# The 42 dummy products at the head of TensorE's queue, on a 32 by 32 tile of the array instead of all of it

## The chip, the cores and the metric

One Trainium2 chip, all 8 cores, two dies of four. The batch of 32 is split over the cores, 4 entries each, and every core runs the same program on its own entries. The metric is the time on the device of the slowest core, in microseconds, as the median over the runs.

## What is computed

Two cross-attention blocks follow each other. In both, `ctx` is (32, 64, 256) and `x` is (32, 64, 256). Cut to what matters:

```python
# block 0: latents = x, keys and values from ctx and x together, 16 heads of 16
h = concatenate([ctx, x], axis=1)
q = latents @ q_w + q_b
k, v = split(h @ kv_w + kv_b)
attn = softmax(where(mask, q @ k.T / 16, -inf))
a = attn @ v @ out_w + out_b + latents
out = rmsnorm(a, postnorm_w)
x1 = gelu(out @ mlp_w1 + mlp_b1) @ mlp_w2 + mlp_b2 + latents

# block 1: 8 heads of 64, channels first, positions 256
xn = (x1 - mean) * rsqrt(var + 1e-5) * gamma + beta      # over all of one entry
q = Wq @ xn + bq
k, v = split(Wkv @ ctx + bkv)
att = softmax(q.T @ k / 8)
result = x1 + Wo @ (att @ v) + bo
```

## The kernel before, in words

The whole kernel is one straight program of named steps. The table `ORDER` writes out by hand, for each engine, in which order its steps run. A second table, `BANKS`, writes out which step's result uses which of PSUM's eight banks, one after the other. A step waits for the steps whose results it reads and for the last reader of its bank. SyncE issues twelve loads, in the order h0, h1, sm, wq, msk, wv, ctx, l1w, w2, w1, xq, wo2, and at the end two stores.

TensorE's order begins like this:

- The **dummies**, lines 399 to 402: TensorE waits until VectorE has zeroed `warm` (line 612), and then multiplies zeros by zeros `WARM` = 42 times, from bf16 `warm` into bank 7. Nothing reads the result. `K` and all that follows stands behind them in TensorE's queue.
- **K** and **Q** (`K.1.0 K.0.0 K.0.1 Q.0 Q.1 K.1.1`): the keys and queries of block 0, float32 products of 128x128 with 512 or 256 columns, each recorded as two. They need h0, h1 and wq. In the trace they write `bank` from `hk`, or from `hk,wq`.
- **s.0** and **s.1**: the scores of the first and the second pair of entries, each in two halves (`s.0.0`, `s.0.1`). A group begins with four products of a single row each that bring the mask in (`mrow,onesb`), and goes on with 16 products of 32 rows, four of them side by side in the four row groups of the array (`kT,QD`).
- **V.0** (`wvi,hk`) and **WS** (`l1w` and `small,l1w`), between s.0 and s.1: WS folds block 1's value and output weights together. It is 8 products of 64 rows with 64 columns and then 8 products of 64 rows with one column.
- Then the transposes of the first softmax (`t0`, line 456), more values, the MLP, and from about 50 us on block 1 with its scores `S`, transposes `t` (line 581) and `PV`.

All products go through the helper `mm`, whose line is 391, so most of TensorE's rows carry L391, and they are told apart by their tiles.

Of the kernel before, what the change touches and what calls it, by code (L numbers as in the profile page):

```python
# [224 lines left out]
def build(nc, h0_d, h1_d, sm_d, msk_d, wq_d, wv_d, ctx_d, l1w_d, xq_d, wo2_d, w1_d, w2_d, out_d):  # L225
    with ExitStack() as es:
        def sb(name, shape, dt=F32):
            return es.enter_context(nc.sbuf_tensor(name, shape, dt))
# [4 lines left out]
        bank = [es.enter_context(nc.psum_tensor(f"bank{i}", [128, 512], F32)) for i in range(8)]  # L233
# [22 lines left out]
        onesb, warm = sb("onesb", [128, 128], BF16), sb("warm", [128, 2], BF16)  # L256
# [53 lines left out]
        def steps_of(engine):  # L310
            return order[engine]
# [75 lines left out]
        def _(e):  # L387
            w = Waits(e, covers)

            def mm(out, lhsT, rhs, start, stop):  # L390
                return e.matmul(out, lhsT, rhs, start=start, stop=stop, skip_group_check=True)  # L391
# [6 lines left out]

            w.wait_ge(warm_init, 1)
            for _ in range(WARM):  # L400
                zeros = warm[:, 0:1].to_broadcast([128, 128])
                mm(bank[7][:, 0:128], zeros, zeros, True, True)
            for name, *key in steps_of("PE"):
                if name == "K":
                    m, kt = key
# [632 lines left out]
```

## Time and profile before

| | us |
|---|---|
| three runs | 118.90, 118.51, 118.89 |
| median | 118.89 |
| the profiled execution, device time | 118.78 |
| span of its slowest core (core 5), first to last instruction | 116.6 |
| spans of the eight cores | 114.7 to 116.6 |
| TensorE busy on core 5 | 112.3 |

The profile is of one execution and shows the slowest core unless another is named. A span leaves out some 2 us before the first and after the last instruction. The clock column (PEclk) gives TensorE's granted clock as a share of full speed: 1.00 is the 2.4 GHz level, 0.50 the 1.2 GHz level. Matmuls are pipelined: a record's duration is from its start to its modelled end, so records overlap, and how fast products follow each other is read from their starts.

### The profile page before, as it was taken

To read this page: it belongs to the slowest core of one execution; us is meant where nothing else is said; L and a number is where in the kernel's file an instruction comes from. 1 tells how busy PE (TensorE), PEld (TensorE's weight loads), DVE (VectorE), ACT (ScalarE), POOL (GpSimd) and SP (SyncE) were. 2 spreads that over 40 slices of the span, in tenths; PEclk is the share of its full clock that TensorE was granted. 3 is DMA by queue.
4 is the path that set the end of the run, shared out by engine and by line. 5 is a ranking of instruction groups with operands and counts; after the bars stand their busy time and mean duration, and the time that the engine had idled before them with its cause. 6 is when DMAs were issued, how large, how long until landed. Compare 5 with 4: busy or idle time off the path is not lost.

```text
span 116.6 us, 2394 instructions; the slowest of 8 cores (114.7 to 116.6 us)
## 1 busy us (share of the span) xinstructions
PE 112.3 (96%) x902; PEld 86.4 (74%) x902; DVE 79.0 (68%) x172; ACT 75.1 (64%) x267; POOL 41.6 (36%) x46
## 2 busy tenths in 40 slices
PE   6979999999999999999999999999999999999990
PEld 6836789855853998996687976769786869859750
DVE  0056677795597880325987999896995888899401
ACT  0036397938897527058989799795889388881600
POOL 1000015359520110010006896295660583398000
PEclk9999875788888888888888888888888888888887
DMA  1999999300000000000000000000000000001001
GB/s 44 285 262 313 328 320 305 136 0 6 0 3 0 6 0 0 0 0 0 0 6 0 0 0 3 6 0 0 0 0 6 0 0 0 6 0 45 0 0 45
DMA packets 1890, 6.19 MB, mean 53 GB/s; under 512 B 340, under 2 KB 600, under 8 KB 1624
## 3 DMA queue, kind: packets, MB, share of 16 engines
q1 hardware_dynamic: 1880, 6.05, 16.6%
q8 instruction: 7, 0.11, 0.4%
q14 instruction: 3, 0.02, 0.1%
HBM read 5.79 MB, written 0.26 MB: 52 GB/s over the span
## 4 chain that ended last, share of the span: by engine, by line
PE 87%; DMA 5%; POOL 3%; DVE 1%; SPq 1%; issue 0%
PE bank L391 68%; PE bank L581 14%; DMA wq<-in_wq 5%; PE bank L456 4%; POOL probs L949 3%; SPq L358 1%; PE bank L482 1%; DVE nm L763 1%; DVE y L788 0%; DVE X L687 0%; SPq L367 0%; DVE rs L770 0%
## 5 line engine op out<-in xcount | busy, mean ns | idle before, releaser
L949 POOL TENSOR_TENSOR probs<-probs,rs 128x512 f32<-128x512 f32 x27 | 29.5, 1115 | 23.8 <-DVE rs L770 23.6
L898 ACT ACTIVATE probs<-bank,nm 128x256 f32<-128x256 f32 x64 | 29.5, 485 | 5.1 <-DVE nm L763 4.2
L763 DVE TENSOR_REDUCE nm<-bank 128x2 f32<-128x512 f32 x32 | 20.8, 680 | 4.0 <-PE bank L391 3.9
L581 PE MATMUL bank<-wvi,probs 128*128 128x128 f32 x128 | 18.9, 309 | 0.0
L391 PE MATMUL bank<-probsT,Vp 128*64 128x256 f32 x128 | 18.4, 442 | 0.0
L581 PEld LDWEIGHTS bank<-wvi,probs 128*128 128x128 f32 x128 | 16.5, 157 | 1.9 <-DVE probs L775 0.6
L391 PEld LDWEIGHTS bank<-probsT,Vp 128*64 128x64 f32 x128 | 9.7, 155 | 6.5 <-issue 1.2
L898 ACT ACTIVATION_READ_ACCUMULATOR probs<-bank,nm 128x1 f32 x64 | 13.9, 217 | 0.0
L925 POOL TENSOR_TENSOR probs<-probs,rs 128x512 f32<-128x512 f32 x6 | 6.2, 1039 | 20.8 <-DVE rs L660 20.8
L906 ACT COPY probsT<-bank 128x512 f32<-128x512 f32 x16 | 8.9, 590 | 6.3 <-PE bank L581 6.3
L820 ACT ACTIVATE probs<-bank,nm 128x128 f32<-128x128 f32 x32 | 11.2, 393 | 2.6 <-DVE nm L654 2.6
L782 DVE COPY probsT<-bank 128x512 f32<-128x512 f32 x16 | 10.5, 681 | 2.4 <-PE bank L581 2.4
L391 PE MATMUL bank<-k1h,q1h 64*128 64x256 f32 x64 | 10.6, 330 | 0.0
L391 PE MATMUL bank<-k1l,q1h 64*128 64x256 f32 x64 | 9.7, 301 | 0.0
L391 PE MATMUL bank<-k1h,q1l 64*128 64x256 f32 x64 | 9.7, 301 | 0.0
L391 PE MATMUL bank<-ynT,w 128*128 128x128 f32 x64 | 9.4, 310 | 0.0
L863 ACT ACTIVATE hm<-bank,small 128x128 f32<-128x128 f32 x16 | 4.6, 371 | 7.3 <-PE bank L391 7.2
L391 PEld LDWEIGHTS bank<-ynT,w 128*128 128x128 f32 x64 | 9.0, 223 | 0.2 <-DVE Vp L759 0.2
L391 PE MATMUL bank<-w,hm 128*128 128x256 f32 x32 | 9.2, 444 | 0.0
L391 PEld LDWEIGHTS bank<-k1h,q1h 64*128 64x128 f32 x64 | 6.9, 215 | 2.5 <-DVE probsT L782 1.6
L391 PEld LDWEIGHTS bank<-w,hm 128*128 128x128 f32 x32 | 6.8, 221 | 1.6 <-issue 0.4
L820 ACT ACTIVATION_READ_ACCUMULATOR probs<-bank,nm 128x1 f32 x32 | 7.5, 233 | 0.0
(98 smaller groups left out, 175.9 us busy)
## 6 DMA issues: line engine op xcount, KB each, us to landing
w<-in_w SPq DMA_DIRECT2D x2, 1024.0 KB, 13.6
hk<-in_h SPq DMA_DIRECT2D x2, 384.0 KB, 4.4
l1w<-in_l1w SPq DMA_DIRECT2D x1, 640.0 KB, 9.3
wo<-in_wo SPq DMA_DIRECT2D x1, 576.0 KB, 16.1
CX<-in_ctx SPq DMA_DIRECT2D x1, 512.0 KB, 6.9
xq<-in_xq SPq DMA_DIRECT2D x1, 512.0 KB, 15.4
wvi<-in_wv SPq DMA_DIRECT2D x1, 320.0 KB, 5.9
wq<-in_wq SPq DMA_DIRECT2D x1, 256.0 KB, 6.0
```

What stands on the lines that cost most here:

```text
L358: e.dma_start(hk[kt][:, :], (h0_d, h1_d)[kt][:, :]).then_inc(loads[name], 16)
L391: return e.matmul(out, lhsT, rhs, start=start, stop=stop, skip_group_check=True)
L456: t = e.transpose(pb[:, j * 128:(j + 1) * 128], E0[c][:, r, j, :], ident)
L581: t = e.transpose(pb[:, a:a + 128], probs[:, ring(i, j), qh, kh * 128:(kh + 1) * 128], ident)
L763: e.tensor_reduce(nm1[:, ring(i, j), :], bank[place["S", i, j]][:, :].rearrange("p (q t) -> p q t", q=2), AX.X, ALU.max, negate=True).then ...
L782: e.tensor_copy(probsT[:, ring(i, j), :, :], bank[place["t1", i, j]][:, :].rearrange("p (k q) -> p k q", k=2)).then_inc(dve_steps, 1)
L820: t = e.activation(E0[c][:, r, j, :], bank[place["s", c, r]][:, j * 128:(j + 1) * 128], ACT.Exp, bias=nm0[:, c, k:k + 1], scale=1.0, accum ...
L863: t = e.activation(hm[:, m, u * 128:(u + 1) * 128], bank[place["W1", u, k]][:, i * 128:(i + 1) * 128], ACT.Gelu_apprx_tanh, bias=sm("b1")[ ...
L898: t = e.activation(probs[:, k, qh, :], bank[place["S", i, j]][:, qh * 256:(qh + 1) * 256], ACT.Exp, bias=nm1[:, k, qh:qh + 1], scale=1.0, ...
L906: e.copy(probsT[:, ring(i, j), :, :], bank[place["t1", i, j]][:, :].rearrange("p (k q) -> p k q", k=2)).then_inc(act_steps, 1)
L925: e.tensor_tensor(E0[c][:, r, :, :], E0[c][:, r, :, :], rs0[:, c, 4 * r:4 * r + 4].unsqueeze(2).to_broadcast([128, 4, 128]), ALU.mult).the ...
L949: e.tensor_tensor(probs[:, k, :, :], probs[:, k, :, :], rs1[:, k, :].unsqueeze(2).to_broadcast([128, 2, 256]), ALU.mult).then_inc(pool_ste ...
```

## The change

The dummies' stationary operand becomes 32 rows by 32 columns, their moving operand 32 rows by 128 columns, and their output 32 partitions by 128 columns of the same bank. Their number, their place, their data type and what they wait for stay. Every line below moves down by one.

```diff
             w.wait_ge(warm_init, 1)
             for _ in range(WARM):
-                zeros = warm[:, 0:1].to_broadcast([128, 128])
-                mm(bank[7][:, 0:128], zeros, zeros, True, True)
+
+                mm(bank[7][0:32, 0:128], warm[0:32, 0:1].to_broadcast([32, 32]), warm[0:32, 0:1].to_broadcast([32, 128]),
+                   True, True)
             for name, *key in steps_of("PE"):
```

## Rows read from the trace of the kernel before

**Rows 1.** The page: span, TensorE's busy time, busy tenths in 40 slices.

```profile
span 116.6 us, 2394 instructions; the slowest of 8 cores (114.7 to 116.6 us)
...
PE 112.3 (96%) x902; PEld 86.4 (74%) x902; DVE 79.0 (68%) x172; ACT 75.1 (64%) x267; POOL 41.6 (36%) x46
...
PE   6979999999999999999999999999999999999990
```

**Rows 2.** The page: the chain that ended last, by engine.

```profile
PE 87%; DMA 5%; POOL 3%; DVE 1%; SPq 1%; issue 0%
```

**Rows 3.** Second mask group, cores 1, 6, 0, 2, 5: start us, us, operation, count.

```profile
16.50 0.31 PE L391 MATMUL bank<-mrow,onesb 1*128 1x256 bf16 x4
...
17.08 0.31 PE L391 MATMUL bank<-mrow,onesb 1*128 1x256 bf16 x4
...
17.71 0.31 PE L391 MATMUL bank<-mrow,onesb 1*128 1x256 bf16 x4
...
16.75 0.31 PE L391 MATMUL bank<-mrow,onesb 1*128 1x256 bf16 x4
...
17.14 0.31 PE L391 MATMUL bank<-mrow,onesb 1*128 1x256 bf16 x4
```

**Rows 4.** Spans and mean granted clock of these cores.

```profile
core 0: 115.9 us, clock 0.829
core 1: 114.7 us, clock 0.830
core 2: 116.4 us, clock 0.819
...
core 5: 116.6 us, clock 0.820
core 6: 115.5 us, clock 0.829
```

**Rows 5.** Opening in order of time: core 0, then core 5, then core 3.

```profile
0.91 4.66 PE L391 MATMUL bank<-warm 128*128 128x128 bf16 x42 [0.91 <-DVE warm L612]
5.37 3.37 PE L391 MATMUL bank<-hk 128*128 128x512 f32 x6
...
0.91 3.88 PE L391 MATMUL bank<-warm 128*128 128x128 bf16 x42 [0.91 <-DVE warm L612]
4.63 2.79 PE L391 MATMUL bank<-hk 128*128 128x512 f32 x6
...
4.60 1.93 PE L391 MATMUL bank<-hk 128*128 128x512 f32 x4
```

**Rows 6.** Stretches of core 5: length, PE busy (records), PEclk, DMA share, GB/s.

```profile
8.00:12.00 4.00, 3.83 (x34) 0.95 1.03 315
12.00:16.00 4.00, 4.00 (x40) 0.81 0.99 321
...
13.90:17.30 3.40, 3.40 (x45) 0.81 0.99 325
17.40:20.70 3.30, 3.30 (x44) 0.50 0.95 311
```

**Rows 7.** Core 5 in order of time, from Q to the 1-column products.

```profile
8.09 1.99 PE L391 MATMUL bank<-hk,wq 128*128 128x256 f32 x8 [0.67 <-DMA wq<-in_wq]
...
11.01 1.64 PE L391 MATMUL bank<-kT,QD 32*128 32x128 f32 x32
...
14.90 1.30 PE L391 MATMUL bank<-l1w 64*128 64x64 f32 x16
16.02 1.19 PE L391 MATMUL bank<-small,l1w 64*128 64x1 f32 x16
```

**Rows 8.** The same stretch of core 1.

```profile
13.90:17.30 3.40, 3.40 (x59) 0.81 0.97 314
```

**Rows 9.** Core 5, instructions on `warm`: count, min/median/max ns.

```profile
L391 PEld LDWEIGHTS bank<-warm x42: 98/152/152, 0.9 to 4.5; 128*128 128x128 bf16 x42
L391 PE MATMUL bank<-warm x42: 219/314/314, 0.9 to 4.6; 128*128 128x128 bf16 x42
```

## The prediction

> **What bounds the kernel now.** I read the page's busy times and slices first, then the chain of waits, then the opening of the program in order of time on several cores, because the edit touches nothing but the opening. TensorE is busy for 112.3 us of the 116.6 us span, and its digit is 9 in 37 of the 40 slices [rows 1]. The chain that ended last is 87% TensorE [rows 2]. So work that TensorE does later at the start should end later by as much, unless something else was already late. Comparing cores shows that it does. The second group of mask products starts at 16.50 us on core 1, 17.08 us on core 6 and 17.71 us on core 0, and those cores end at 114.7, 115.5 and 115.9 us: 98.2 to 98.4 us remain on all three [rows 3, 4]. Every microsecond lost before 16 us is lost at the end.
>
> The second thing that sets the end is TensorE's clock. The 42 dummies show its first rise, which the clock column does not (it stands at full from the span's start). On core 0 they last from 0.91 us until the first real product at 5.37 us: 4.46 us / 42 = 106 ns for 128 columns, the pace of the 1.2 GHz level. On core 5 the first real product starts at 4.63 us, 0.74 us earlier [rows 5]. At double pace the time saved equals the time spent at that pace, so core 5 was at 2.4 GHz from 4.63 - 0.74 = 3.9 us. Core 0 rose later: its six records of the first real products take 3.37 us against 2.79 on core 5, 0.58 us more, so 1.16 us of them ran at half speed, and it rose at 5.37 + 1.16 = 6.5 us. The clock thus came up 3.0 us (core 5) to 5.6 us (core 0) after the engine's first product at 0.91 us.
>
> The clock also falls again. On core 5 it stands at 0.50, the 1.2 GHz level, from 17.4 to 20.7 us. From 13.9 to 17.3 us, before it fell, TensorE was busy the whole time by the profile [rows 6]. Part of that time went to 64-row products of 64 columns and to 64-row products of a single column [rows 7]. Core 1 did the same work and kept 0.81 [rows 8]. The price is seen in the ends: core 2 starts the mask products at 16.75 us and ends at 116.4, 99.7 us later, and core 5 starts at 17.14 and ends at 116.6, 99.5 us later, against 98.2 without the fall [rows 3, 4]. That is 1.3 to 1.5 us. So the slowest core is one with a late start, a low stretch, or both.
>
> **The change part by part.** It adds no instruction, moves none and changes no wait: 42 products stay 42, at the head of TensorE's queue, each with one weight load. Only the tile goes from 128 rows and 128 columns of the array to 32 and 32; the moving operand keeps 128 columns.
>
> Term 1, the dummies themselves. Streaming 128 columns takes 106 ns at the low level [rows 5], whatever the tile. The weight load shrinks from 128 to 32 columns, but it was hidden beside the streaming (98 to 152 ns each, overlapped) [rows 9]. So they cost the same at the same clock: 0 us. From below: were they much faster, the first real product could still not start before its load lands; the earliest start is 4.60 us on core 3 [rows 5], which would give core 5 nothing and core 0 0.77 us. From above: if load and product of one small tile no longer overlapped, each would cost up to the 314 ns from start to end of one dummy [rows 9], and 42 x 314 = 13.2 us would put the first real product at 14 us. The nearest row for small tiles is the mask group's 32-row products, 32 records in 1.64 us, 51 ns each with a load apiece [rows 7]. They overlap, so I take 0.
>
> Term 2, what the dummies earn. They were there before the real work, and the clock rose on core 5 while they ran. The trace has no small tile working alone, so whether it still earns the rise has to be bounded. One end is that it does, and the cost is 0. The other is that one sixteenth of the array counts for next to nothing. I take the second, because of rows 6 and 7: the fall came after a stretch in which the engine was issuing all the time but used half the rows for 64-column products and hardly any columns after that. Being occupied did not hold the clock up.
>
> The sum for that end, on core 5: all 42 dummies run at the low level, so real work starts at 5.37 us, as on core 0 [rows 5]. The rise then has to be earned by the real products, 3.0 to 5.6 us after they start: at 8.4 to 11.0 us. With eight cores at different points of that spread and the slowest one counting, I take 11.0. Before, core 5 did 11.0 - 4.63 = 6.37 us less the 0.67 us wait for the weights of Q [rows 7] = 5.70 us of full-speed work by then. After the change it does (11.0 - 5.37) / 2 = 2.82 us. Missing are 2.88 us, made up at 2.88 us if the clock is full afterwards, or at 2.88 / 0.81 = 3.6 us if it is at 0.81, where it stands from 12 us on [rows 6]. With a rise at 8.4 us it is 3.10 - 1.52 = 1.58 us missing, and 1.6 to 2.0 us late. The 0.67 us wait disappears, since the weights have landed by then, and it is already subtracted. I take 3.0 us. The low stretch of 17.4 us should stay for some core: the same weak products then run 3 us later.
>
> The profiled execution took 118.78 us, with its 116.6 us span, and the median of the three runs is 118.89, so no correction is due. 118.78 + 3.0 = 121.8 us.
>
> **The rivals.**
> - *A small tile earns the clock as a full one does.* Then nothing changes: the same 42 x 106 ns at the low level, the same rise, 118.8 us. For it: the dummies multiply zeros and raised the clock anyway [rows 5], so it isn't the arithmetic that counts. Against it: rows 6 and 7. The Trainium skill (TensorE: Matmul & The Clock Gate, "What's actually happening") has the gate set by how busy the engine has recently been, which would make this rival the outcome, 118.8 us. The trace speaks for it with the dummies of zeros and against it with the fall on core 5 after a fully busy stretch.
> - *The opening draws less and the 0.81 level comes later.* This is the rival on the other side. The clock goes from full to 0.81 between 8 and 16 us [rows 6]. If small dummies still raise the clock, and the step to 0.81 is put off by what they no longer draw, each microsecond gained is worth 0.19 us. If all 3.9 us of the dummies counted, that is 0.7 us, or 118.1 us. It decides from 3.1 us of delay on (0.6 us of gain). Against it: the dummies' data are zeros.
> - *Load and product of one tile stop overlapping.* At the 150 ns of a weight load beyond the 106 ns of streaming, the dummies end at 0.91 + 42 x 0.256 = 11.7 us. That is 7 us late and about 126 us. Against it: the mask products [rows 7].
> - *The change doesn't reach the hardware as written*, and the tile is still 128 wide: 118.8 us. I hold this at 1 in 100 and count it with the first rival.
>
> **How the numbers follow.** My forecast has 0.63. The first rival has 0.29, of which 0.02 may be measured on either side. The later 0.81 has 0.05, and the lost overlap 0.03. A measurement of this kernel can tell about 0.5%, 0.6 us, from no change. Slower: 0.63 + 0.03 + 0.01 = 0.67. Same: 0.27. Faster: 0.05 + 0.01 = 0.06. The forecast's own range is 118.78 + 1.6 = 120.4 us (rise at 8.4 us, made up at full clock) to 118.78 + 3.6 = 122.4 us (rise at 11.0 us, made up at 0.81). To leave out no more than 2 in 10, the range must reach the first rival. Runs of this kernel lie up to 0.4 us apart, so I start that much below 118.78 and end 0.2 us above 122.4: 118.4 to 122.6 us.
>
> **What would show it.** In the changed profile the dummies should last about 4.6 us on every core, as now on core 0, and the first real product should start at 5.4 us everywhere. If I am right, the six records after it take over 4 us instead of 2.79, and the second mask group starts near 20 us on core 5 instead of 17.14, with some 98 to 100 us left from there. If the dummies on any core finish before 5.3 us, the small tile does earn the rise and my forecast is wrong. If they take over 5 us, the overlap is lost. If the time is right but the second mask group is no later, the loss came from further low stretches and the reason is wrong.

## The result, and the profile after

The changed kernel takes 106.87 us (three runs, 106.66 to 106.93) against 118.89 before (118.51 to 118.90). The ratio is 0.900, interval 0.895 to 0.904. I had predicted 121.8 us, and slower. In the profiled execution all eight cores got faster, by 10 to 13 us each, and not only the slowest. The page of the changed kernel answers [rows 1, 2]:

```profile
span 104.8 us, 2394 instructions; the slowest of 8 cores (103.2 to 104.8 us)
...
PE 99.8 (95%) x902; PEld 76.0 (73%) x902; DVE 78.6 (75%) x172; ACT 74.2 (71%) x267; POOL 41.5 (40%) x46
...
PEclk9999999999999999999999999999999999999999
...
PE 76%; ACT 12%; DVE 9%; issue 1%
```

The third line is the news. The granted clock has no slice below 9. The same line of the kernel before stood at 0.81 (the digit 8) to the end, but for the low stretch:

```profile
PEclk9999875788888888888888888888888888888887
```

The view of the cores, answering [rows 4], says the same for each of them:

```profile
core 0: 104.6 us, clock 1.000
core 1: 104.8 us, clock 1.000
core 2: 103.2 us, clock 1.000
```

The opening on core 5, answering [rows 5, 7, 3], then the first real products, Q and the second mask group of core 1, and the second mask group of core 2 (start us, us, operation, count):

```profile
0.91 4.66 PE L391 MATMUL bank<-warm 32*32 32x128 bf16 x42 [0.91 <-DVE warm L613]
5.50 5.03 PE L391 MATMUL bank<-hk 128*128 128x512 f32 x6
10.36 1.89 PE L391 MATMUL bank<-hk,wq 128*128 128x256 f32 x8
12.09 1.02 PE L391 MATMUL bank<-hk 128*128 128x512 f32 x2
...
18.53 0.29 PE L391 MATMUL bank<-mrow,onesb 1*128 1x256 bf16 x4
...
5.50 5.49 PE L391 MATMUL bank<-hk 128*128 128x512 f32 x6
10.78 2.17 PE L391 MATMUL bank<-hk,wq 128*128 128x256 f32 x8
...
19.23 0.29 PE L391 MATMUL bank<-mrow,onesb 1*128 1x256 bf16 x4
...
17.66 0.29 PE L391 MATMUL bank<-mrow,onesb 1*128 1x256 bf16 x4
```

The first signs of the forecast are there. The dummies take 4.66 us, real work starts at 5.50 us, and its first six records take 5.03 us against 2.79. They are 2.24 us longer, so 4.48 us of them ran at the 1.2 GHz level, and core 5 rose at 5.50 + 4.48 = 10.0 us. Core 2's six records take 4.16 us in the same view, so it rose at 8.2 us. The later signs are not: the second mask group starts 1.4 us later than before on core 5, at 18.53 us, where I had put it near 20, and then 104.1 - 18.53 = 85.6 us remain in place of 99.5, where I had put 98 to 100. The dummies themselves, answering [rows 9]:

```profile
L391 PEld LDWEIGHTS bank<-warm x42: 97/145/145, 0.9 to 5.2; 32*32 32x32 bf16 x42
L391 PE MATMUL bank<-warm x42: 284/309/309, 0.9 to 5.3; 32*32 32x128 bf16 x42
```

The clock, answering [rows 6, 8], as three stretches of core 5 and one of core 1. The clock column does not show the first rise, so it stands at 1.00 here even before 10.0 us:

```profile
8.00:12.00 4.00, 4.00 (x12) 1.00 1.02 307
12.00:16.00 4.00, 3.80 (x46) 1.00 0.99 316
17.40:20.70 3.30, 3.28 (x67) 1.00 0.94 325
...
17.40:20.70 3.30, 3.28 (x71) 1.00 0.97 318
```

Neither the step to 0.81 nor the low stretch at 17.4 us is left.

The step to 0.81 is a matter of chance for each pair of neighbouring cores (0 and 1, 2 and 3, 4 and 5, 6 and 7), and one pair is enough for the time of the slowest core. So pairs at 0.81 are counted below as well, over all executions of a kernel.

### The profile page after: what moved, and what is told of

It is laid out like the page before. It is cut to its first block, busy times and chain, and to the rows that moved or that the text cites. A ratio compares the mean times of both kernels' runs of the same rounds, so it can differ in the third digit from the quotient of the medians.

```text
span 104.8 us, 2394 instructions; the slowest of 8 cores (103.2 to 104.8 us)
## 1 busy us (share of the span) xinstructions
PE 99.8 (95%) x902; PEld 76.0 (73%) x902; DVE 78.6 (75%) x172; ACT 74.2 (71%) x267; POOL 41.5 (40%) x46
## 4 chain that ended last, share of the span: by engine, by line
PE 76%; ACT 12%; DVE 9%; issue 1%
PE bank L391 63%; PE bank L582 12%; ACT probs L821 11%; DVE nm L764 3%; DVE probs L665 2%; DVE probs L776 1%; DVE nm L655 1%; ACT kT L800 1%; PE bank L457 1%; PE bank L483 1%; DVE probsT L783 1%; ACT Vp L890 1%; DVE y L789 0%; DVE X L688 0%; DVE st L693 0%
## 5 line engine op out<-in xcount | busy, mean ns | idle before, releaser
L582 PE MATMUL bank<-wvi,probs 128*128 128x128 f32 x128 | 16.3, 277 | 0.5 <-ACT probs L899 0.2
L582 PEld LDWEIGHTS bank<-wvi,probs 128*128 128x128 f32 x128 | 13.8, 142 | 2.7 <-issue 1.2
L391 PE MATMUL bank<-probsT,Vp 128*64 128x256 f32 x128 | 15.4, 385 | 0.0
L899 ACT ACTIVATION_READ_ACCUMULATOR probs<-bank,nm 128x1 f32 x64 | 14.0, 219 | 0.0
L391 PEld LDWEIGHTS bank<-probsT,Vp 128*64 128x64 f32 x128 | 8.6, 136 | 4.9 <-issue 1.0
L391 PE MATMUL bank<-k1h,q1h 64*128 64x256 f32 x64 | 10.0, 307 | 0.0
L821 ACT ACTIVATION_READ_ACCUMULATOR probs<-bank,nm 128x1 f32 x32 | 8.7, 274 | 0.0
L391 PE MATMUL bank<-ynT,w 128*128 128x128 f32 x64 | 8.0, 279 | 0.0
L391 PEld LDWEIGHTS bank<-k1h,q1h 64*128 64x128 f32 x64 | 6.2, 186 | 2.2 <-DVE nm L764 0.8
L391 PEld LDWEIGHTS bank<-ynT,w 128*128 128x128 f32 x64 | 7.5, 192 | 0.3 <-issue 0.3
L391 PE MATMUL bank<-w,hm 128*128 128x256 f32 x32 | 7.6, 386 | 0.0
```

What stands on the lines that cost most here:

```text
L582: t = e.transpose(pb[:, a:a + 128], probs[:, ring(i, j), qh, kh * 128:(kh + 1) * 128], ident)
L821: t = e.activation(E0[c][:, r, j, :], bank[place["s", c, r]][:, j * 128:(j + 1) * 128], ACT.Exp, bias=nm0[:, c, k:k + 1], scale=1.0, accum ...
L899: t = e.activation(probs[:, k, qh, :], bank[place["S", i, j]][:, qh * 256:(qh + 1) * 256], ACT.Exp, bias=nm1[:, k, qh:qh + 1], scale=1.0, ...
```

## The experiments

| kernel | us, median (lowest to highest) | pairs at 0.81 | kernel before, beside it |
|---|---|---|---|
| no dummies | 105.94 (105.68 to 106.31) | 0 of 16 | 24 of 28 |
| 20 whole-array dummies | 105.68 (105.62 to 105.73) | 0 of 8 | 24 of 28 |
| 84 whole-array dummies | 120.20 (120.09 to 120.30) | 5 of 8 | 24 of 28 |
| 42 small, 42 whole-array | 122.78 (122.65 to 122.80) | 10 of 12 | 24 of 28 |
| first products twice | 108.36 (108.09 to 123.53) | 2 of 12 | 8 of 12 |
| zeros before Q | 109.25 (109.08 to 122.58) | 1 of 12 | 8 of 12 |
| 42 whole-array, pause before Q | 120.54 (119.81 to 121.39) | 9 of 16 | 8 of 12 |
| loads held back | 113.99 and 126.06 | 1 of 8 | 8 of 12 |
| K and Q of zeros | 104.42 (104.37 to 104.50) | 0 of 16 | 45 of 52 |
| twice, small dummies between | 110.36 (110.11 to 110.37) | 0 of 16 | 45 of 52 |
| 20 whole-array, then twice | 108.60 (107.64 to 122.64) | 1 of 16 | 45 of 52 |
| 42 of 128 rows, 64 columns | 119.07 (118.14 to 119.82) | 32 of 32 | 45 of 52 |
| twice, 42 whole-array between | 111.11 (110.90 to 111.33) | 0 of 16 | 46 of 52 |
| 30 whole-array | 118.50 (117.31 to 119.14) | 32 of 44 | 46 of 52 |
| 42 of 32 rows, 128 columns | 107.09 (107.02 to 107.17) | 0 of 8 | 46 of 52 |
| the changed kernel again | 106.79 (106.61 to 106.95) | 0 of 16 | 5 of 28 |
| 20 whole-array again | 106.01 (105.67 to 107.04) | 0 of 16 | 5 of 28 |

Rows with the same last column ran together on one chip: from the top, chips 13, 15, 8, 13 and 0. The kernel before stepped down with very different frequency on them, so only rows with the same last column are compared closely. The kernel of the row "K and Q of zeros" leaves out block 0's keys and queries apart from their biases.

**Is it the small tile, or the late rise?** Four kernels. The first three are the kernel before with another `WARM`, 0, 20 and 84; the last is the changed kernel with 42 whole-array dummies behind the small ones.

```diff
-WARM = 42
+WARM = 0
```

```diff
                 mm(bank[7][0:32, 0:128], warm[0:32, 0:1].to_broadcast([32, 32]), warm[0:32, 0:1].to_broadcast([32, 128]),
                    True, True)
+            for _ in range(WARM):
+                zeros = warm[:, 0:1].to_broadcast([128, 128])
+                mm(bank[7][:, 0:128], zeros, zeros, True, True)
```

> No dummies at all. Theory A (the late rise of the clock keeps the 0.81 level away, because the first real products, 512 columns each, then run at the 1.2 GHz level): the granted clock stays at 1.00, the first real product starts at 4.6 us and the time is 105.8 to 107 us, about the changed kernel's 106.9 or up to 1 us less. Theory B (it is the small dummies themselves that keep the die from the step, for instance by a load that grows slowly): 0.81 from some 10 to 15 us on and 120 us or more, since the clock also rises late.

> 20 dummies on the whole array, gone after about 3 us, so that they should be too few to raise the clock before real work. Theory A: clock at 1.00 throughout on all cores whose clock rises after the first real products, 106 to 107 us. Theory C (using the whole array in the dummies is what brings the 0.81 level on): 0.81 from about 10 us and 118 us or more.

> 84 dummies on the whole array: the clock rises at 3.7 to 6.5 us as in the kernel before, and the real products start 1.8 to 2.5 us later, all at full speed. Theory A: 0.81 as in the kernel before, but 5 to 6 us after the first real product, so at 12 to 13 us; 120 to 121 us. Theory C: 0.81 at 10 to 11 us as before, and the same time.

> 42 small dummies, then 42 on the whole array, then real work, so that the clock rises at 7 to 10 us, mostly ahead of the first real products at about 9 us, which run at full speed. Theory A: the 0.81 level comes, some 5 us after the first real product, and the time is 121 to 123 us. If it stays away (109 to 111 us), the late rise counts by its time in the program and not by what runs right after it.

Theory A holds in all four, and theory B fell with the first. Without any small dummy the step stays away, as long as the clock rises after real work has begun. With small dummies ahead it comes, if whole-array ones then raise the clock first. Core 3 of that kernel in its profiled execution, first the real work's start, then stretches:

```profile
9.71 2.79 PE L391 MATMUL bank<-hk 128*128 128x512 f32 x6
...
12.00:14.00 2.00, 2.00 (x10) 1.00 1.01 326
14.00:16.00 2.00, 1.92 (x24) 0.88 0.94 303
16.00:20.00 4.00, 3.99 (x38) 0.81 1.00 318
```

Six records in 2.79 us mean full speed from the start. A mean of 0.88 over 14 to 16 us is 0.12 / 0.19 of the stretch at 0.81, so the step was at 14.7 us, 5.0 us after real work began. The same sum for core 5 before gives 0.05 / 0.19 x 4 = 1.1 us, so 10.9 us, 6.3 us after its start with 0.67 us of waiting inside [rows 5 to 7]. With 84 dummies, core 3 does the same:

```profile
7.25 2.79 PE L391 MATMUL bank<-hk 128*128 128x512 f32 x6
...
12.00:12.50 0.50, 0.50 (x2) 0.92 1.01 324
```

There the step was at 12.3 us by the same sum, 5.0 us after real work began. Theory C had it at 10 to 11 us. Over all cores that stepped down in these three profiled executions the distance is 4.3 to 6.4 us. So it is the start of real work at full speed that the step follows, and not the start of the program or of the dummies.

**What kind of work brings it?** The first kernel has no dummies and issues the first three real products twice:

```diff
+            for m, kt in ((1, 0), (0, 0), (0, 1)):
+                w.wait_ge(loads[f"h{kt}"], 16)
+                mm(bank[place["K", 1]][:, :], wk[kt][:, m * 128:(m + 1) * 128], hT[kt][:, :, :], True, True)
             for name, *key in steps_of("PE"):
```

The second has no dummies either, and zeros on the whole array before Q:

```diff
                     m, = key
+                    for _ in range(14 if m == 0 else 0):
+                        mm(bank[7][:, :], warm[:, 0:1].to_broadcast([128, 128]), warm[:, 0:1].to_broadcast([128, 512]),
+                           True, True)
                     pb, = take(("Q", m))
```

The third is the kernel before with a pause of small dummies in the same place, and the fourth the kernel before with later loads:

```diff
                     m, = key
+                    for _ in range(24 if m == 0 else 0):
+                        mm(bank[7][0:32, 0:128], warm[0:32, 0:1].to_broadcast([32, 32]),
+                           warm[0:32, 0:1].to_broadcast([32, 128]), True, True)
                     pb, = take(("Q", m))
```

```diff
                 elif name == "wv":
+                    w.wait_ge(*done("K", 1, 1))
                     e.dma_start(wvi[:, :], wv_d[:, :]).then_inc(loads["wv"], 16)
```

> No dummies, and the first three real products issued twice on the same real data (extra work, the first copy is overwritten), so that the clock rises during the first copy at 7 to 10 us and the second copy, Q and the last K product run at full speed, some 4.5 to 5.5 us of them. Theory A (0.81 comes after about 5 us of these dense products at full speed, wherever they stand): 0.81 from 14 to 16 us, at least on most pairs of cores, and 121 to 123 us. Theory F (dummies on the whole array have to come first): 1.00 throughout and 108 to 109 us.

> No dummies ahead, but 14 products of zeros on the whole array with 512 bf16 columns each between the third K product and Q, 3.0 us at full speed (extra work, read by nobody), so that the array is occupied without a pause from the rise through Q, for 6 us or more. Theory A in the form that real data must be multiplied: clock 1.00 throughout, 108.5 to 109.5 us. Theory A in the form that occupation alone counts: 0.81 from 12 to 15 us, 122 us.

> The kernel before with its 42 dummies on the whole array, and 24 small dummies (32 by 32) between the third K product and Q, 1.3 us at full speed, a pause in the dense real work while the engine stays occupied. If about 5 us of dense work must stand together, the step to 0.81 stays away, real work begins early at full speed, and the time is 104.5 to 106 us, below both kernels. If a pause of this length doesn't help, 0.81 comes at 11 to 12 us and the time is 119 to 120.5 us. Core 5 of the kernel before had a pause of 0.67 us there and still stepped down.

> The kernel before, its dummies included, with every load after the mask's held back until the last K product is done, so that K and Q run at full speed without the loads beside them. Theory E (the step needs the DMA traffic beside the products): clock 1.00, and the loads come 6 us later, 105 to 112 us. Theory A (products alone): 0.81 from about 10 us as before, 119 to 126 us.

Theory A as I had put it fell with the first. There nearly all of the second copy, Q and the last K product ran at full speed, and only 2 of 12 pairs stepped down. Zeros in between didn't bring it on either, 1 of 12. That kernel too began its real work at the low level, though, which will turn out to protect, so it can't say by itself whether occupation is enough; the run with zeros in K and Q says that. The pause doesn't help: 9 of 16 pairs, and within one execution the same program is seen both ways (cores of the profiled one):

```profile
core 0: 117.7 us, clock 0.828
core 1: 117.5 us, clock 0.828
core 2: 104.1 us, clock 1.000
core 3: 103.7 us, clock 1.000
```

With the loads held back, the DMA engines were 15% busy beside K and Q (the 0.15 in the first line below, core 0), and 1 of 8 pairs stepped down against 8 of 12. With so few executions that is a hint that the loads have a part in it, and no more. TensorE then waited for late loads, 3.05 us in one piece on core 0, and after that its clock fell in another way, to the 1.2 GHz level:

```profile
5.00:11.00 6.00, 6.00 (x22) 1.00 0.15 38
...
19.60 1.31 PE L392 MATMUL bank<-l1w 64*128 64x64 f32 x16 [3.05 <-DMA l1w<-in_l1w]
...
22.00:28.00 6.00, 6.00 (x56) 0.57 0.99 316
```

**Does the data matter, and what protects?** The first kernel is the one before with a moving operand of zeros in K and (in the same way) in Q:

```diff
-                    mm(bank[place["K", m]][:, :], wk[kt][:, m * 128:(m + 1) * 128], hT[kt][:, :, :],
+                    mm(bank[place["K", m]][:, :], wk[kt][:, m * 128:(m + 1) * 128], zz[:, :],
```

The second adds small dummies to the kernel with two copies, between the first copy and the program; the third is that kernel with `WARM = 20`, its dummies ahead of both copies:

```diff
+            for _ in range(24):
+                mm(bank[7][0:32, 0:128], warm[0:32, 0:1].to_broadcast([32, 32]), warm[0:32, 0:1].to_broadcast([32, 128]),
+                   True, True)
             for name, *key in steps_of("PE"):
```

The fourth is the changed kernel with dummies of all rows and half the columns:

```diff
-                mm(bank[7][0:32, 0:128], warm[0:32, 0:1].to_broadcast([32, 32]), warm[0:32, 0:1].to_broadcast([32, 128]),
+                mm(bank[7][0:64, 0:128], warm[:, 0:1].to_broadcast([128, 64]), warm[:, 0:1].to_broadcast([128, 128]),
+                   True, True)
```

> The kernel before with its dummies, but K and Q multiply a moving operand of zeros in place of ctx and x (left out: block 0's keys and queries apart from their biases). Same products, same times, same early rise of the clock. If the step to 0.81 comes from what real data draw at full speed in the first products, it stays away on nearly all pairs of cores: 104 us (the cores of the kernel before that kept 1.00 ended at 101 to 103). If it comes from the early rise or from the engine's occupation, whatever the data: 0.81 on two to four of the four pairs and 118 to 119 us.

> No dummies ahead; a first copy of the three K products, in which the clock rises, then 24 small dummies (a pause of 1.3 us in the real work at full speed), then the program. Real work so begins a second time, all at once and at full speed, 5.5 us of it, with no dummy on the whole array before. Theory S (the step to 0.81 comes when real work begins abruptly at full speed): 0.81 on most pairs and 121 to 124 us. Theory F (a run of dummies on the whole array must come first) or the time in the program: 1.00 on nearly all pairs and 109 to 110.5 us.

> 20 dummies on the whole array (too few to raise the clock), then the first three K products twice. Against the run without dummies and with the same two copies, where 2 of 12 pairs stepped down. Theory F: with dummies on the whole array ahead, most pairs step down, 121 to 123 us. Theory S: the real work begins at the low level and speeds up inside, so few pairs step down, 108 to 109 us.

> 42 dummies of 128 rows and 64 columns of the array. If they still raise the clock before real work (last start of a dummy before 5.1 us on some cores), the time is that of the kernel before, 118 to 119.5 us, with 0.81 on most pairs. If half the array earns no rise either: as the small tile, 106.5 to 107.5 us and the first real product at 5.4 to 5.5 us on all cores.

With zeros in K and Q no pair steps down, though the whole-array dummies raise the clock early. Core 3:

```profile
0.91 3.95 PE L392 MATMUL bank<-warm 128*128 128x128 bf16 x42 [0.91 <-DVE warm L614]
4.70 2.79 PE L392 MATMUL bank<-zz,hk 128*128 128x512 f32 x6
7.84 1.99 PE L392 MATMUL bank<-zz,wq 128*128 128x256 f32 x8 [0.35 <-DMA wq<-in_wq]
```

These are the same products at the same pace as in [rows 5, 7], so neither the early rise nor the engine's occupation is enough. The data of K and Q count. What they draw was not measured. The Trainium skill (TensorE: Matmul & The Clock Gate, "Seeing it yourself") describes a limit on peak current that takes the clock to 13/16, and says that operands of zeros don't trip it. The step to 0.81 and this run agree. The page has the whole die step together once a third core is busy, and advises to budget the lower clock for sustained dense matmul on all cores. Here the measurement decides otherwise: pairs of cores stepped down singly (core list above), and the changed kernel kept all eight at 1.00.

The kernel with small dummies between its two copies speaks against theory S: 0 of 16, though real work begins anew at full speed. The one with 20 dummies ahead, 1 of 16, speaks against theory F, unless the dummies must raise the clock themselves. The next kernels decide that. With dummies on half the columns the clock rose late, but early enough for the step: in the profiled execution real work starts at 5.5 us on core 3 and its six records take 3.25 us, so the rise is at 6.4 us, after 0.9 us of real work. All 32 pairs stepped down.

The first kernel is again the one with two copies, with whole-array dummies between the first copy and the program:

```diff
+            for _ in range(42):
+                zeros = warm[:, 0:1].to_broadcast([128, 128])
+                mm(bank[7][:, 0:128], zeros, zeros, True, True)
             for name, *key in steps_of("PE"):
```

The second has `WARM = 30`, and the third has dummies of 32 rows and all columns:

```diff
-                mm(bank[7][0:32, 0:128], warm[0:32, 0:1].to_broadcast([32, 32]), warm[0:32, 0:1].to_broadcast([32, 128]),
+                mm(bank[7][:, 0:128], warm[0:32, 0:1].to_broadcast([32, 128]), warm[0:32, 0:1].to_broadcast([32, 128]),
```

> No dummies ahead. A first copy of the three real K products, in which the clock rises, then 42 dummies of zeros on the whole array, 2.3 us at full speed, then the program with its real work at full speed from the start. Theory P (real work done shortly before protects): 1.00 on nearly all pairs, 111 to 112 us. Theory F (a run of whole-array dummies right ahead of real work at full speed brings the step): 0.81 on most pairs as in the run with small and then whole-array dummies (10 of 12), 123 to 126 us.

> The kernel before with 30 dummies on the whole array in place of 42; they end at 4.1 us. On cores whose clock now rises before or just after real work begins, more of K and Q runs at full speed than with 20 dummies (0 of 8 pairs at 0.81). If the step depends on how much of them does, some pairs step down, between the 0 of 8 and the 24 of 28 with 42 dummies, and the median is 105 us where no pair does and 118 us where one does. If the rise still comes late everywhere: 105 to 106 us.

> 42 dummies of 32 rows and all 128 columns of the array. If the rows alone decide what a dummy earns: as the changed kernel, rise at 8 to 11 us, 1.00 throughout, 106.5 to 107.5 us. If the columns do: as the kernel before, 0.81 on most pairs, 118 to 119.5 us. In between (as with half the columns, where the clock rose at 5.2 to 6.5 us): 0.81 as well.

The first decides between P (real work just before protects) and F. Core 0, its opening and two stretches of it:

```profile
4.40 4.53 PE L391 MATMUL bank<-hk 128*128 128x512 f32 x6 [4.40 <-DMA hk<-in_h]
8.76 2.63 PE L391 MATMUL bank<-warm 128*128 128x128 bf16 x42
11.23 2.79 PE L391 MATMUL bank<-hk 128*128 128x512 f32 x6
13.86 1.89 PE L391 MATMUL bank<-hk,wq 128*128 128x256 f32 x8
...
11.00:14.00 3.00, 3.00 (x14) 1.00 0.98 309
14.00:18.00 4.00, 3.80 (x47) 1.00 1.02 341
```

From 8.76 us on this is the opening that steps down in the kernel before: zeros on the whole array, then K and Q at full speed. It differs in what lies ahead, 4.4 us of real work of which (4.53 - 2.79) x 2 = 3.5 us ran at the 1.2 GHz level. 0 of 16 pairs stepped down. F fell, P stands. One rival is left beside P: the second start of real work comes at 11 us or later here, and the latest step seen in a trace was at 14.7 us, so a time after which the step no longer comes is not ruled out. The kernels with two plain copies speak against it. Their second copy began at 7.8 to 9.8 us (the start of Q less the 2.6 us that a copy takes at full speed), no later than real work began in the kernel that stepped down at 14.7 us, and only 3 of 28 pairs stepped down.

30 dummies are streamed by 0.91 + 30 x 0.106 = 4.1 us, and real work starts at 4.3 us. The clock rises sooner after that than with 20, and the step is back in 32 of 44 pairs. The opening on cores 0, 2 and 3, and their ends:

```profile
4.26 3.81 PE L391 MATMUL bank<-hk 128*128 128x512 f32 x6
...
4.29 3.74 PE L391 MATMUL bank<-hk 128*128 128x512 f32 x6
...
3.98 2.79 PE L391 MATMUL bank<-hk 128*128 128x512 f32 x6
...
core 0: 115.2 us, clock 0.829
core 1: 115.1 us, clock 0.828
core 2: 101.6 us, clock 1.000
core 3: 101.6 us, clock 1.000
```

Core 0 and core 2 ran real work for 1.9 to 2.0 us at the low level (1.02 and 0.95 us longer than 2.79, doubled). One pair stepped down and one didn't, though core 3 of that pair had no real work at the low level at all. So the low-level time of a pair doesn't decide its case; it shifts the odds of a kernel. With 20 dummies, core 0's six records took 4.32 us, so 3.1 us at the low level, and none did. The kernels can be put side by side by the real work that the cores of the profiled executions ran at the low level. Where it was 2.7 us or more on every core (the changed kernel, no dummies, 20 dummies, 32 rows, and the repeats below), 0 of 76 pairs stepped down, 32 of these on chip 13. With 0 to 2.2 us (30 dummies) it was 32 of 44, and with 0 to 1.0 us (half the columns) 32 of 32. Fewer rows alone were enough to lose the early rise: with 42 dummies of 32 rows by 128 columns the rise came at 8.6 us at the earliest (core 7), as with the small tile.

**Does it repeat?**

> The changed kernel again. If real work run first at the low level protects: 1.00 on all pairs again and 106.9 us, within 0.4 us. If the three runs so far were luck (the kernel before keeps 1.00 on one pair in seven or so): a pair at 0.81 in some execution, 119 us or more there.

> 20 whole-array dummies again, beside the changed kernel: real work starts at 4.0 to 4.9 us in place of 5.5, still at the low level, so 105.7 us against 106.9, 0.8 to 1.4 us less. If the earlier start only brings the rise forward by chance, the two are the same within 0.4 us.

It repeats. As a test it is a weak one, because on this chip the kernel before stepped down in only 5 of 28 pairs, and in three of its seven executions in none. Those three took 104.77, 104.77 and 104.80 us, and the other four 118.23 to 119.89. That is the direct measure of both terms. The step costs 13.4 to 15.1 us, and the late rise costs the changed kernel 106.79 - 104.8 = 2.0 us (ratio 1.019, interval 1.016 to 1.022). Twenty dummies on the whole array were 0.8 us faster than the changed kernel here, but their four executions spread from 105.67 to 107.04. On chip 13, twenty or none were about 1 us below the first result of the changed kernel. So I call it likely and not settled.

## Why the prediction was wrong

- **The dummies cost the same.** Right: 4.66 us on every core looked at, real work at 5.50 us against the 5.37 forecast. Load and product kept overlapping.
- **The small tile earns no rise.** Right: the rise moved to 8.2 us (core 2) up to 11.3 us (core 1, all of whose six records ran low, and 0.56 us of Q), where I had 8.4 to 11.0. The first rival, the busy engine that gets its clock, fell with it: the engine was issuing from 0.91 us on. That the tile decides is shown by the runs, 42 dummies each of 32 rows, of 64 columns and of the whole array. My evidence for it, the fall of core 5 after its 64-column and 1-column products, was weaker than I took it for, as the same products at 1.00 brought no fall on any core of the changed kernel.
- **The price of the late rise.** I took 3.0 us from a band of 1.6 to 3.6. It measured 2.0 us. Made up at full clock, my own bounds are 1.6 and 2.9 us, and 2.0 lies between them. The 3.0 us came from the 0.81 level and from pairing the early rise of core 5 with the latest rise after.
- **The failed step.** The sum 118.78 + 3.0 kept the 0.81 level to the end ("or at 2.88 / 0.81 = 3.6 us if it is at 0.81, where it stands from 12 us on"). It took the level as given and put its change at nothing. The runs show in its place that the level went away, and that this is worth 13.4 to 15.1 us, against which the 2.0 us of the late rise are small. The level was the largest item on the page, 0.19 of nearly the whole span, and it hung on the very microseconds that the change moves. My second rival had the mechanism, a later step to 0.81, but tied it to the dummies' own draw and to an early rise, and let it be put off by at most 3.9 us. What it needed was the question what would bring the step at all. On core 5 the 0.81 level held from 10.9 to 116.6 us, less the 3.4 us of the low stretch: 102 us. At 0.19 us each, the rival was worth up to 19 us of TensorE's time, and I priced it at 0.7.
- **The low stretch stays.** Wrong. No core of the changed kernel fell to 0.50; the one-column products went by at 1.00.
- **Every microsecond at the start is one at the end.** Right, at full speed too: from the second mask group 104.8 - 19.23 = 85.6 us remain on core 1, 85.6 on core 5 and 103.2 - 17.66 = 85.5 on core 2. What was wrong is the 98 to 100 us that I put there. A faster clock doesn't pass on as a start does: TensorE's share of the chain fell from 87% to 76%, and ScalarE and VectorE now hold 21% of it. That fits 19 us of TensorE's time coming out as 13.4 to 15.1 us at the end.

Shown: the step needs real data in K and Q (0 of 16 pairs against 45 of 52); it follows the start of real work at full speed by some 5 us, 4.3 to 6.4 in three traces; some 3 us of real work at the low level first keep it away, with or without dummies, small or whole. Not shown: why a low-speed start protects. An abrupt start of real work is not enough of a reason: in two kernels with two copies, real work began anew at full speed after dummies, and 0 of 32 pairs stepped down. A few pairs stepped down all the same: 4 of 72 in the five kernels with two copies or with zeros before Q. So the risk is lowered and not gone. Open as well is the part that the loads play.

## What to carry to other kernels

Before pricing a change to the opening of a kernel on all cores, ask what set the clock level of everything after it; a level that lasts to the end outweighs every row that the change touches. Raising the clock with dummies before the first real work gained 1 to 2 us here when nothing went wrong, and lost 13 us or more when a pair stepped down, which was the case in 40 of the 43 executions of the kernel before that ran beside the experiments; letting the first few microseconds of real work run at the low level was the better bet. Read the clock of every core in several executions: a single profile in which all cores stand at 0.81 looks like a fixed property of the chip.

## What the runs showed that I had not expected

- The step to 0.81 goes by pairs of neighbouring cores. In no execution of any kernel here was one core of a pair at 0.81 and its neighbour at 1.00, while single pairs stepped down beside three that didn't.
- Once missed in the opening, the step never came later: in all seven executions of the changed kernel the eight cores ran at 1.00 to the end, through the MLP and all of block 1, on real data.
- How often the same program steps down differs much between chips: 24 of 28 and 46 of 52 pairs on chip 13 at two times, 45 of 52 on chip 8, 8 of 12 on chip 15, and 5 of 28 on chip 0.
